# Where VectorE turns a core's own images: in the pairs of the token stages, or before them

### Which function is being tuned?

```python
x = x + conv_ref(ln_c(x), P, lam, gamma, beta)
t = x.reshape(B, C, H * W).transpose(0, 2, 1)          # 1024 tokens of 128 channels for each image
t = t + ffn_ref(ln_t(t), gate_w, gate_b, weight1, weight2)
return t.transpose(0, 2, 1).reshape(B, C, H, W)

def conv_ref(x, P, lam, gamma, beta):                  # batch norm over all 256 images
    y = lam[0] * einsum('bchw,ckh->bckw', x, P)
    y = where(y >= 0, y, 0.2 * y)
    return gamma * (y - mean(y)) * rsqrt(var(y) + 1e-5) + beta

def ffn_ref(x, gate_w, gate_b, weight1, weight2):      # 64 experts, each takes 8 tokens of an image
    probs = softmax(einsum('bsd,ed->bse', x, gate_w) + gate_b, axis=1)
    topv, topi = top_k over the tokens, K = 8
    pooled = einsum('bked,bke->bed', x[topi], topv)
    h = gelu([pooled, 1] @ weight1)
    out = [h, 1] @ weight2
    return zeros.at[topi].add(out * topv)
```

### What was edited?

`turn_y` now takes the image's number. The 16 images of the last chunk but one are the core's own images 0 to 15. Of them 0 to 7 are turned in the drain of the last chunk, two in each u from 64 to 67, between DVE's statistics of its steps; 8 and 9 behind the last statistics, where images 0 and 1 were turned before; and 10 to 14 behind the batch norm's last instruction on DVE and ahead of the first step. `turned_by` spreads images 15 to 31 over the steps -1 to 12, one in each and two in the steps 2, 6 and 10; before, the steps -1 to 13 turned two each. The order of DVE's other work, and the code of the other engines, stay as they are.

```diff
--- before.py
+++ after.py
@@ -51,6 +51,10 @@
 W1_RING, W2_RING = 3, 3
 M_RING = 11
 
+EARLY_TURNS = 10
+BN_TURNS = 5
+MORE_TURNS = (2, 6, 10)
+
 
 SHARES_FIRST = {"P": 14, "A": 14, "D": 4}
 SHARES = {"P": 17, "A": 13, "D": 2}
@@ -81,6 +85,12 @@
 def quads_before(m):
 
     return sum(dve_quads(i) for i in range(max(m, 0)))
+
+
+def turned_by(p):
+
+    first = EARLY_TURNS + BN_TURNS
+    return first if p < -1 else min(B, first + p + 2 + sum(1 for i in MORE_TURNS if i <= p))
 
 
 def share(u, which):
@@ -964,6 +974,20 @@
                         src = evicted(m)[:, :, b * COLS:(b + 1) * COLS]
                     dve.bn_stats(y_st[g % 2][:, t, b, :, :].rearrange("p h t -> p (h t)"), src).then_inc(y_dve, 1)
 
+            def turn_y(n):
+
+                if n == 0:
+                    wait_normed(dve, NGROUPS - GPC + 2)
+                    wait_for(dve, v_done, GROUPS * (CHUNKS - 1))
+                    wait_for(dve, v_last, GROUPS // 2 * (CHUNKS - 1))
+                    wait_for(dve, y_act, GROUPS // 2 * (CHUNKS - 1))
+                elif n == GB:
+                    wait_for(dve, v_last, STEPS // 2)
+                    wait_for(dve, y_act, STEPS // 2)
+                wait_for(dve, ty_ready, n)
+                dve.transpose(slot(n).rearrange("p (s a k) -> p a k s", a=WQ, k=KW),
+                              y_of(n).rearrange("p (q a k) -> p a k q", k=KW, a=WQ)).then_inc(ty_ready, 1)
+
             stats(0, 0)
             stats(0, 1)
             invert(0)
@@ -973,12 +997,16 @@
                     stats(u + 1, 1)
                 if u > GPC:
                     finish(2 * (u - GPC) - 1)
+                if NGROUPS <= u < NGROUPS + GPC:
+                    turn_y(2 * (u - NGROUPS))
                 if u < NGROUPS:
                     normalise(u)
                 if u + 1 < NGROUPS:
                     invert(u + 1)
                 if GPC <= u < NGROUPS + GPC:
                     finish(2 * (u - GPC))
+                if NGROUPS <= u < NGROUPS + GPC:
+                    turn_y(2 * (u - NGROUPS) + 1)
                 if u == 2:
                     dve.wait_ge(gate_here, 16)
                     dve.reduce_sum(gate_mean[:, 0:1], gate_rows, AX.X).then_inc(gate_step, 1)
@@ -1002,13 +1030,6 @@
             def wide(r):
                 return r.unsqueeze(2).to_broadcast((P, 16, E))
 
-            def turn_y(q, b):
-
-                n = 2 * q + b
-                wait_for(dve, ty_ready, n)
-                dve.transpose(slot(n).rearrange("p (s a k) -> p a k s", a=WQ, k=KW),
-                              y_of(n).rearrange("p (q a k) -> p a k q", k=KW, a=WQ)).then_inc(ty_ready, 1)
-
             def step2(p, first, early, mid, late, later, last_):
                 def stats(q, b):
                     place = x1t[q % 4, b]
@@ -1033,12 +1054,13 @@
                     wait_for(dve, r_ready, 2 * p + 2)
                     wait_for(dve, lt_ready, p)
                     dve.tensor_tensor(ls.rearrange("p k (b e) -> p (k b) e", e=E), psm, wide(r2[p % 3]), ALU.mult).then_inc(ls_done, 1)
-                if first:
-                    turn_y(p + 2, 0)
+                early_turn, late_turns = turned_by(p - 1), turned_by(p)
+                if early_turn < late_turns:
+                    turn_y(early_turn)
                 if early:
                     stats(p + 1, 0)
-                if first:
-                    turn_y(p + 2, 1)
+                for n in range(early_turn + 1, late_turns):
+                    turn_y(n)
                 if mid:
 
                     wait_for(dve, lt_ready, p + 1)
@@ -1061,9 +1083,8 @@
                     dve.reciprocal(inv[:, p:p + 1], small[:, 2:3]).then_inc(inv_ready, 1)
 
 
-            dve.wait_ge(y_dve, quads_before(STEPS))
-            dve.wait_ge(y_act, STEPS // 2)
-            step2(-2, first=True, early=False, mid=False, late=False, later=False, last_=False)
+            for n in range(2 * GPC, EARLY_TURNS):
+                turn_y(n)
 
             dve.wait_ge(bn_sum, 1)
             dve.tensor_copy(bn[:, 0:2], banks(0, 1)[:, 0:2]).then_inc(bn_step, 1)
@@ -1078,6 +1099,8 @@
                                      op0=ALU.mult, op1=ALU.subtract).then_inc(bn_rs, 1)
             dve.wait_ge(bn_rs, 3)
             dve.tensor_scalar(bn_b, bn[:, 4:5], -1.0, None, ALU.mult).then_inc(bn_step, 1)
+            for n in range(EARLY_TURNS, EARLY_TURNS + BN_TURNS):
+                turn_y(n)
             run_phase2(step2, -1)
 
             dve.wait_ge(pt_taken, NP)
```

### What does the profiler show before the change?

One profiled execution on the slowest core, in us unless ns is written; L12 is line 12 of the kernel. 1 busy time (PEld: TensorE's weight loads), 2 busy tenths in 40 slices (PEclk: granted clock), 3 DMA queues, 4 the chain that ended last, 5 costly groups with the idle time before them and its releaser, 6 DMA issues.

```text
span 1141.5 us, 41905 instructions; the slowest of 8 cores (1131.7 to 1141.5 us)
## 1 busy us (share of the span) xinstructions
PE 631.3 (55%) x16033; PEld 507.3 (44%) x16033; DVE 907.5 (80%) x2095; ACT 765.4 (67%) x1561; POOL 746.1 (65%) x1790
## 2 busy tenths in 40 slices
PE   0075464454454564664554466357678876766362
PEld 0064453454444453554453344256667764443221
DVE  5899999999999999999999995569999971111183
ACT  2799899899899899899899897345656532100010
POOL 3998898899899899899899893146666651000000
PEclk9967767767776576576566655578988888988797
DMA  8966645646646646546646600156666639999999
GB/s 279 309 226 223 223 150 224 223 151 223 224 150 223 216 157 223 206 169 223 223 150 224 224 4 3 18 96 132 134 125 136 139 98 269 305 312 314 277 342 337
DMA packets 70098, 225.04 MB, mean 197 GB/s; under 512 B 4300, under 2 KB 8268, under 8 KB 69772
## 3 DMA queue, kind: packets, MB, share of 16 engines
q1 hardware_dynamic: 58156, 187.77, 48.2%
q0 software_dynamic: 4608, 16.78, 8.8%
q10 hardware_dynamic: 7136, 17.83, 4.5%
HBM read 196.15 MB, written 26.08 MB: 195 GB/s over the span
## 4 chain that ended last, share of the span: by engine, by line
POOL 50%; issue 14%; DVE 10%; PE 10%; DMA 9%; ACT 4%; ACTq 1%; POOLq 1%; DVEq 0%; SPq 0%
POOL arena_g L1131 37%; DMA arena_w<-weight 6%; DVE arena_g L1009 3%; PE ps L533 2%; PE ps L713 2%; DVE arena_g L1097 1%; POOL arena_s L1113 1%; POOL arena_s L1116 1%; POOL arena_s L1120 1%; DVE arena_w L1019 1%; POOL arena_s L1114 1%; POOL arena_s L1123 1%; ACT arena_g L774 1%; POOL arena_s L1122 1%; POOL arena_s L1118 1%
## 5 line engine op out<-in xcount | busy, mean ns | idle before, releaser
L547 PE MATMUL ps<-arena_g,arena_w 64*64 64x128 f32 x3584 | 191.2, 389 | 214.0 <-POOL arena_g L1131 108.0
L547 PEld LDWEIGHTS ps<-arena_g,arena_w 64*64 64x64 f32 x3584 | 172.1, 204 | 231.7 <-issue 231.6
L1131 POOL TENSOR_SCALAR arena_g<-arena_w,arena_s 128x128 f32<-128x128 f32 x538 | 236.8, 463 | 8.2 <-POOL arena_s L1123 8.2
L1131 POOL TENSOR_SCALAR arena_g<-arena_g,arena_s 128x128 f32<-128x128 f32 x538 | 237.1, 463 | 4.1 <-POOL arena_s L1123 3.4
L533 PE MATMUL ps<-arena_g,arena_w 32*32 32x128 f32 x9216 | 177.6, 344 | 99.1 <-issue 42.4
L533 PEld LDWEIGHTS ps<-arena_g,arena_w 32*32 32x32 f32 x9216 | 136.9, 119 | 138.5 <-issue 126.6
L774 ACT ACTIVATE arena_g<-arena_g,arena_s 128x128 f32<-128x128 f32 x418 | 168.0, 485 | 40.9 <-POOL arena_s L1123 32.0
L774 ACT ACTIVATE arena_g<-arena_w,arena_s 128x128 f32<-128x128 f32 x418 | 168.5, 489 | 15.6 <-POOL arena_s L1123 15.5
L931 DVE BATCH_NORM_STATS2 arena_s<-arena_w 128x6 f32<-128x256 f32 x512 | 169.9, 410 | 9.2 <-DMA arena_w<-rest_tiles 9.2
L931 DVE BATCH_NORM_STATS2 arena_s<-arena_g 128x6 f32<-128x256 f32 x512 | 169.7, 409 | 1.1 <-DMA arena_g<-rest_tiles 1.1
L965 DVE BATCH_NORM_STATS2 arena_s<-arena_w 128x6 f32<-128x512 f32 x224 | 136.3, 671 | 0.2 <-issue 0.2
(11 more groups left out here) (153 smaller groups left out, 1171.1 us busy)
## 6 DMA issues: line engine op xcount, KB each, us to landing
arena_g<-rest_tiles SPq DMA_DIRECT2D x28, 2048.0 KB, 12.9
arena_w<-rest_tiles SPq DMA_DIRECT2D x27, 2048.0 KB, 9.1
arena_w<-weight SPq DMA_DIRECT2D x32, 1024.0 KB, 13.2
arena_g<-own_x POOLq DMA_DIRECT2D x31, 512.0 KB, 5.6
out<-arena_g ACTq DMA_DIRECT2D x31, 512.0 KB, 14.2
arena_w<-own_tiles SPq DMA_DIRECT2D x4, 2048.0 KB, 8.9
arena_g<-own_tiles SPq DMA_DIRECT2D x4, 2048.0 KB, 10.7
m_scratch<-arena_w SPq DMA_DIRECT2D x16, 512.0 KB, 3.1
```

What stands on the lines that cost most here:

```text
L547: last = pe.matmul(half[2 * S * c:2 * S * c + 2 * S, at:at + 2 * COLS - 1:2], both[rows, j * QUADS + q, :], z[g % 2][rows, :, :, (4 * q + ...
L1131: last = pool.tensor_scalar(home(n)[:, k, :, :], raw(n)[:, k, :, :], ln_r[i][:, s:s + 1], ln_nmr[i][:, s:s + 1], ALU.mult, ALU.add)
```

### How fast was the old version?

| | before |
|---|---|
| time, median of 3 | 1139.91 us |
| time of the profiled execution | 1143.09 us |
| its span on the slowest core (core 0) | 1141.5 us |
| spans of the 8 cores | 1131.7 to 1141.5 us |
| DVE busy over the span | 907.5 us (80%) |
| ACT, POOL busy | 765.4 us (67%), 746.1 us (65%) |
| PE busy | 631.3 us (55%) |
| DVE transposes (line 1009) | 32, mean 2.1 us, from 725.9 to 919.3 us |

### What was predicted before the run?

DVE was taken to bound the token stages. Terms: -18.9 (pairs 1 to 12), -2.8 (last step), +2 (PE), -2 (first two steps), +4.4 (drain) = -17.3 us, so 1122.6 us; predicted 1123 us, 8 in 10 between 1117 and 1131 us.

### Faster or slower?

Run time went down by 1.1%.

| | before | changed |
|---|---|---|
| time, median | 1139.39 us (4 runs) | 1126.75 us (4 runs, 1126.26 to 1129.22) |
| ratio to before | | 0.9892, 95% interval 0.9878 to 0.9906 |
| spans of the 8 cores | 1131.7 to 1141.5 us | 1117.0 to 1125.6 us |
| DVE busy | 907.5 us | 907.4 us |

A forecast was written before the change was run, and what follows sets the result against it.

The forecast's parts named there:

- The mechanism: Token stages: DVE bounds the pair steps, so taking 13 of 30 transposes out of them moves the end one for one.
- The cost in the drain: Drain: eight more transposes on DVE, 16.4 us, end the last statistics 4.4 us later, ahead of the batch norm.
- The gap ahead of the first pair: Before the first pair: five transposes fit while PE waits 11.29 us for an added image; first two steps 2 us shorter.
- The steps behind the last transposes: End of the pairs: the last step loses both transposes, but PE's transposes of the logits soon bind: 2.8 us, not 4.2.
- the gain of the steps 1 to 12: Pairs 1 to 12: nine transposes of 2.1 us leave, 18.9 us, less 2 us for PE.
- 2 us back for PE: About ten one-transpose steps: 10.1 us each instead of 9.9, because of PE's logits chain; 2 us taken off the gain.
- PE's chain: One-transpose steps: PE's logits matmuls end 8.8 us after DVE scaled the logits before; only 8.7 us would be left.
- The rival that would have made it slower: Pairs: added images' arrival and PE's order hold steps at about 12 us, leaving the drain's loss: 1144.3 us; chance slower 0.04.

### Why was the prediction right, and which term was too large?

The prediction was 1123 us, in a range of 1117 to 1131 us; the time was 1126.75 us, 12.6 us less than before where 17.3 us were forecast. The mechanism was right, and one term of the sum was too large.

**The cause.** The kernel is faster because DVE sets the length of the token stages' steps (one step for each pair of images), and 13 of the 30 transposes that stood in them now stand elsewhere. Before, a step with two transposes lasted 12.05 us and DVE was busy 71.3 of 73.0 us; with one transpose it lasts 10.1 us when nothing else holds it. The 15 steps took 15.4 us less. When the eight transposes of the drain were put back into the steps, the 15 steps took 9.0 us more than in the changed kernel again, with 12.07 us for a step with two transposes and 10.08 us for one with one at the full clock.

**The cost in the drain was read rightly.** Eight transposes now stand among the convolution's last statistics, while PE and ACT finish the last chunk. The forecast was +4.4 us, from DVE's idle time in the drain against eight transposes of 2.05 us. It was +3.4 us between the two traces (32.2 to 35.5 us), and leaving these transposes out of the changed kernel took 4.1 us off the drain. They last 17.1 us, so DVE's idle time there took up 13.0 us of them.

**The gap ahead of the first pair was read rightly.** Five transposes behind the batch norm, where PE waits for the first added image, cost nothing: from the last statistics to the first scaling of the logits both kernels take 29.5 us. The forecast that the first two steps get 2 us shorter came to 1.4 us, all of it in the second; the first, which ends with that first scaling, did not change. The steps behind the last transposes were forecast to get 2.8 us shorter and got 2.3 us shorter.

**The term that was too large is the gain of the steps 1 to 12.** Nine transposes leave these steps. The prediction took 18.9 us for them and gave 2 us back for PE, 16.9 us in all. It was 11.8 us (144.7 to 132.9 us), and 13.3 us in a second profile of the same kernel. The prediction reckoned PE's chain, from DVE's scaling of one pair's logits to the end of PE's next logits matmuls, at the 8.8 us of a single step. In that step PE's transposes were at the lower level of its clock (core 0, the kernel before; eight take 1.06 us at the upper level):

```profile
805.67 1.94 PE L616 MATMUL ps<-ident,arena_w 128*128 128x128 f32 x8 [0.56 <-DVE arena_w L1035]
807.40 1.74 PE L595 MATMUL ps<-ident,arena_g 128*128 128x128 f32 x8
```

The chain has no one length. On core 0 of the changed kernel it took 7.2 us in a step at the full clock and 10.1 us in the next one, where the clock was 0.71 (from the end of the scaling, L1056, to the end of L612):

```profile
819.05 1.22 DVE L1056 TENSOR_TENSOR arena_w<-ps,arena_w 128x1024 f32<-128x1024 f32 x1
825.43 2.08 PE L612 MATMUL ps<-gwt,arena_g 128*64 128x64 f32 x64
831.44 1.23 DVE L1056 TENSOR_TENSOR arena_w<-ps,arena_w 128x1024 f32<-128x1024 f32 x1 [0.30 <-issue]
840.66 2.09 PE L612 MATMUL ps<-gwt,arena_g 128*64 128x64 f32 x64
```

The second of these steps lasted 11.88 us with 9.85 us of work on DVE. Over all cores, one-turn steps at a mean clock of 0.99 or more lasted 10.16 us, close to the 10.1 us that were forecast; those below lasted 11.35 us. 31 of 72 such steps were below, and 31 x (11.35 - 10.1) / 8 is 4.8 us on a core, nearly all of the 5.1 us that were missing. Not all of that is the clock's: in 18 of the 31 PE waited for no DMA, and they hold 3.0 us; in the other 13, with 1.9 us, a lower clock and a late added image stand together. The three steps with two transposes took 12.2 to 12.4 us instead of 12.05 us, 0.6 us in all, which no run explains. Before, a lower clock cost nothing, as steps at either clock lasted 12.05 us: the second transpose hid it.

Experiments show both causes. With transposes of the identity put into PE's gaps, 8 instead of 31 of these steps fell below the full clock. The step behind one with two transposes had lasted 11.3 to 11.9 us at clocks of 0.71 to 0.74 on seven of eight cores; now it lasted 10.1 us on all eight, although PE did more. The twelve steps got 2.4 us shorter against the first profile of the changed kernel and 0.9 us against the second, as late added images still held some of them at 11 us. With the DMAs that add x a step earlier instead, so that PE never waited for one, that step stayed at 11.2 to 11.9 us at clocks of 0.71 to 0.77. The 27 steps below the full clock lasted 11.05 us, 3.2 us on a core over 10.1 us, with no late image in them. With both edits, 62 of the 72 steps were at the full clock and lasted 10.08 us, 15 steps took 157.8 us where the changed kernel on the same chip took 162.3 us, and the time was 1124.61 us against 1129.01 us. The clock and the late images are two causes that add up, and the clock's part of the missing 5.1 us is about 3 us.

What the clock did follows what PE did before. Around the end of a step with two transposes PE idled 2.60 and 1.74 us for DVE, and then its matmuls ran at 1.2 GHz. The Trainium skill (TensorE: Matmul & The Clock Gate, Part 1: The HAM clock gate) says that a monitor in hardware lets the array run at 1.2 or at 2.4 GHz according to how busy PE has been; the traces agree, with eight transposes of 128 columns at 1.94 and 1.06 us, and with the filled gaps, where the clock stayed up. A second transpose in every fourth step therefore has a price beyond its 2.1 us: PE idles in the long step, and the step behind it is often slow as well. Behind a step with two transposes 16 of 24 steps were below the full clock (mean length 11.0 us), elsewhere 15 of 48 (10.5 us); in the second profile it was 17 of 24 and 8 of 48.

**The rival that would have made it slower did not hold, but it had a part in the miss.** It said that arrivals of added images and PE's order keep a step at 12 us whatever DVE does. More than half of the one-turn steps (41 of 72) last 10.2 us. Where the clock was low, PE's order did hold some steps at up to 11.9 us, and arrivals cost a little: with the DMAs a step earlier, the last two steps took 18.3 us instead of 20.1 us.

Open is how much of the gain is lost to the sway between cores: the slowest core's span fell by 15.9 us in the profiled executions, the mean by 14.9 us, the median time by 12.6 us (11.6 us when both kernels were measured again). The length of the stages before the drain differs by up to 9 us from core to core in one execution of the changed kernel, and which core ends last changes with them. No run takes this apart.

### What carries over to other kernels?

When work is taken off the engine that bounds a loop, ask for the next engine at both levels of its clock, not at the durations of one step: a chain of 7.2 us at the full clock took 10.1 us at a clock of 0.71, and the slack of a 10.1 us step was gone. An engine's idle time in a short stage, such as a drain, takes work at a discount (here 4.1 us for 17.1 us of transposes), and work there must be weighed against the whole idle time of the stage, not against the sum of its gaps one by one. A step that is long for one engine leaves the other idle and can be paid for again in the step behind it. Two profiles of one kernel differed here by 1.5 us in the same twelve steps (132.9 and 131.4 us), so a cause of this size is better counted in single steps than read from a total.

### What did the hardware show that was not expected?

PE's clock fell after idle times of 2.60 and 1.74 us with 1.06 us of work between them, and stayed at the upper level where the same stretch held an idle time of 1.83 us and 1.94 us of transposes that nobody reads. In the next step, with eight such transposes more, PE was busy 9.31 us instead of 10.40 us, and the step was 1.8 us shorter. Seven or eight of the eight cores had this step, the one behind the second step with two transposes, below the full clock, in both profiles of the changed kernel and with the DMAs a step earlier, so it goes with the order of the work and not with chance. More work on PE made the step shorter here.
